# Swapped probability tiles carried to their partitions wave by wave through DRAM, instead of group by group within SBUF

### What does this kernel compute?

```python
# layer 0, per graph: x [512, 384], adj [512, 512]
scores = einsum('bqhd,bkhd->bhqk', x @ Wq.T, x @ Wk.T) * 384 ** -0.5 + (adj + adj)
p = softmax(where(row_nonzero, scores, -inf)); p = nan_to_num(p)
x = layernorm(x + einsum('bhqk,bkhd->bqhd', p, x @ Wv.T + bv) @ Wo.T + bo)
# layer 1
scores = einsum('bhqd,bhkd->bhqk', x @ Wq + bq, x @ Wk + bk) / sqrt(32) + beta * adj
p = softmax(where(adj > 0, scores, -9e15))
x = layernorm(x + einsum('bhqk,bhkd->bhqd', p, x @ Wv + bv))
```

### What was edited?

Before, when the 8 swapped slots of a group were there, 16 transfers of 32 partitions each carried them, 2 MB in all. Now each wave goes by itself: one write of 128 partitions (512 KB) to the DRAM tensor `passing`, and, once that has landed, four reads of it (128 KB each) into 128 partitions of `moved_probs`. The reads of a wave are issued behind the write of the next one; those of a group's last wave wait for their own write. `moved_probs` has two buffers and `swapped` one, each divided by waves. The places of the weight loads and adjacency loads between the moves change with it.

```diff
@@ -163,9 +163,9 @@
     return 2 * half + ((h < SWAPPED) if swapped else (h >= SWAPPED))
 
 
-def row_of(h, half):
-
-    return GH * half + (h + SWAPPED) % GH
+def wave_of(unit, g, w):
+
+    return C * nth_group(unit, g) + w
 
 
 def swaps_until(unit, t):
@@ -223,9 +223,10 @@
         minus_s = sb("minus_s", [HELD, GH, N])
         probs = minus_s
         turned_probs = sb("turned_probs", [2, C, GH, 2, P])
-        moved_probs = sb("moved_probs", [C, 2 * GH, C, HD])
-        swapped = sb("swapped", [2, C, 2 * GH, C, HD])
-        late_probs = swapped[:, nth_group(LAST, G - 1) % 2].rearrange("p k r c q -> p (k r c q)")\
+        moved_probs = sb("moved_probs", [2, C, C, SWAPPED, C, HD])
+        swapped = sb("swapped", [C, C, SWAPPED, C, HD])
+        passing = nc.dram_tensor("passing", (2 * C, P, SWAPPED * C * P), F32)
+        late_probs = swapped[:].rearrange("p w k r c q -> p (w k r c q)")\
             .rearrange("p (c h e q) -> p c h e q", c=C, h=GH, e=2)
         minus_max = sb("minus_max", [RING, 2, GH])
         sums = sb("sums", [RING, 2, GH])
@@ -263,6 +264,7 @@
         turned_out = signal("turned_out", SLOTS_OF_UNIT // 2)
         turned_out_dve = signal("turned_out_dve", 0, 0)
         swap_out = signal("swap_out", SLOTS_OF_UNIT // 2)
+        passed = [signal(f"passed{i}") for i in range(2)]
         moved = [signal(f"moved{i}") for i in range(2)]
         o_ready, o_out = signal("o_ready", BLOCKS), signal("o_out", BLOCKS)
         inverting = signal("inverting", 3 * BLOCKS, 0)
@@ -465,19 +467,27 @@
                         sp.wait_ge(normed.sem, normed.at(unit, 1))
                     sp.dma_start(out[unit.graph, P * c:P * c + P], x_rows[:, unit.graph, c]).then_inc(stored.sem, DMA)
 
-            def move_group(unit, g):
+            def move_wave(unit, g, w):
 
                 if not moves(unit, g):
                     return
-                parity = nth_group(unit, g) % 2
-                sp.wait_ge(swap_out.sem, swap_out.at(unit, 2 * GH * (g + 1)))
-                if o_ready.begun(unit, 2 * g):
-                    sp.wait_ge(o_ready.sem, o_ready.at(unit, 2 * g))
+                n, place_in_dram = nth_group(unit, g), passing[wave_of(unit, g, w) % (2 * C)]
+                sp.wait_ge(swap_out.sem, swap_out.at(unit, SWAPPED * (C * g + w + 1)))
+                if w == 0 and n >= 2:
+                    sp.wait_ge(o_ready.sem, 2 * (n - 1))
+                sp.dma_start(place_in_dram, swapped[:, w].rearrange("p k r c q -> p (k r c q)"))                    .then_inc(passed[w % 2].sem, DMA)
+                if w:
+                    fetch_wave(unit, g, w - 1)
+                if w == C - 1:
+                    fetch_wave(unit, g, w)
+
+            def fetch_wave(unit, g, w):
+
+                n, place_in_dram = nth_group(unit, g), passing[wave_of(unit, g, w) % (2 * C)]
+                sp.wait_ge(passed[w % 2].sem, DMA * (wave_of(unit, g, w) // 2 + 1))
                 for a in range(C):
-                    for kq in range(C):
-                        sp.dma_start(moved_probs[HD * kq:HD * kq + HD, a].rearrange("p r c q -> p (r c q)"),
-                                     swapped[HD * a:HD * a + HD, parity, kq].rearrange("p r c q -> p (r c q)"))\
-                            .then_inc(moved[parity].sem, DMA)
+                    sp.dma_start(moved_probs[:, n % 2, w, a].rearrange("p r c q -> p (r c q)"),
+                                 place_in_dram[HD * a:HD * a + HD].rearrange("x (k e) -> k x e", k=C))                        .then_inc(moved[n % 2].sem, DMA)
 
             def unit(own, post, nxt):
                 starting = post is None
@@ -486,31 +496,42 @@
                     sp.wait_ge(w_pool_out.sem, 1)
                     sp.wait_ge(first_lo_out.sem, 1)
                     load_weight(5)
-                if starting:
+                    for w in range(2):
+                        move_wave(own, 0, w)
                     sp.wait_ge(v_placed.sem, v_placed.at(own, G))
                     sp.dma_start(xT_next_raw, features(x_turned[1])).then_inc(xT_next_loaded.sem, DMA)
+                else:
+                    move_wave(post, G - 1, C - 1)
+                    for w in range(2):
+                        move_wave(own, 0, w)
                 if switching:
                     sp.wait_ge(bias_out.sem, bias_out.at(own, C))
                     load_raw_weight(6)
                 elif nxt is not None:
                     load_adj(nxt, 0)
-                if not starting:
-                    move_group(post, G - 1)
-                move_group(own, 0)
+                for w in range(2, C):
+                    move_wave(own, 0, w)
+                if switching:
+                    load_raw_weight(7)
+                for w in range(2):
+                    move_wave(own, 1, w)
                 if starting:
                     sp.wait_ge(w_pool_out.sem, 3)
                     load_xin(1)
                     load_vectors()
                 if switching:
-                    load_raw_weight(7)
                     load_raw_weight(8)
-                move_group(own, 1)
+                for w in range(2, C):
+                    move_wave(own, 1, w)
                 if post is not None and post.layer:
                     store(post)
+                move_wave(own, G - 1, 0)
+                if switching:
+                    sp.wait_ge(w_pool_out.sem, 6)
+                    load_adj(nxt, 0)
+                for w in range(1, C - 1):
+                    move_wave(own, G - 1, w)
                 if nxt is not None:
-                    if switching:
-                        sp.wait_ge(w_pool_out.sem, 6)
-                        load_adj(nxt, 0)
                     load_adj(nxt, 1)
 
             first = Unit(0, 0)
@@ -829,11 +850,12 @@
 
                 n = nth_group(unit, g)
                 pe.wait_ge(moved[n % 2].sem, C * C * DMA * (n // 2 + 1))
+                of = moved_probs[:, n % 2].rearrange("p (e s) a r c q -> p s r c e a q", e=2)
                 for kc in range(C):
                     for h in range(GH):
-                        of = moved_probs[:].rearrange("p a (e r) c q -> p e r c a q", e=2)
-                        mm = pe.matmul(sum_at(unit, g, h)[:, :, chunk_of(h, 0, True)], value(nth_group(unit, g), kc, h),
-                                       of[:, :, row_of(h, 0), kc], start=(kc == 0), stop=(kc == C - 1))
+                        chunk = chunk_of(h, 0, True)
+                        mm = pe.matmul(sum_at(unit, g, h)[:, :, chunk], value(n, kc, h), of[:, chunk, h % SWAPPED, kc],
+                                       start=(kc == 0), stop=(kc == C - 1))
                 mm.then_inc(o_ready.sem, 1)
 
             def weigh_late(unit, wave):
@@ -943,8 +965,8 @@
                 b, g, half, c, h = place(t)
                 late = t % GH < SWAPPED
                 if late:
-                    n = nth_group(unit, g)
-                    act.wait_ge(moved[n % 2].sem, C * C * DMA * (n // 2))
+                    for wave_parity in range(2):
+                        act.wait_ge(passed[wave_parity].sem, DMA * (wave_of(unit, g, 0) // 2))
                 elif o_ready.begun(unit, 2 * g - 3):
                     act.wait_ge(o_ready.sem, o_ready.at(unit, 2 * g - 3))
                 act.wait_ge(turned.sem, turned.at(unit, turns_until(unit, t + 1)))
@@ -1061,11 +1083,11 @@
 
             def swap(unit, t):
                 _, g, half, c, h = place(t)
-                n = nth_group(unit, g)
-                if t % (C * GH) == 0 and n >= 2:
-                    dve.wait_ge(moved[n % 2].sem, C * C * DMA * (n // 2))
+                w = 2 * half + c
+                if t % GH == 0 and nth_group(unit, g):
+                    dve.wait_ge(passed[w % 2].sem, DMA * ((wave_of(unit, g, w) - C) // 2 + 1))
                 dve.wait_ge(expd.sem, expd.at(unit, t + 1))
-                dve.transpose(swapped[:, n % 2, :, row_of(h, half)].rearrange("p k c q -> p c k q"),
+                dve.transpose(swapped[:, w, :, h % SWAPPED].rearrange("p k c q -> p c k q"),
                               probs[:, t // GH % HELD, t % GH, :].rearrange("p (c k q) -> p c k q", c=C, k=C))\
                     .then_inc(swap_out.sem, 1)
 
@@ -1075,7 +1097,8 @@
                 late = t % GH < SWAPPED
                 n = nth_group(unit, g)
                 if late:
-                    dve.wait_ge(moved[n % 2].sem, C * C * DMA * (n // 2))
+                    for wave_parity in range(2):
+                        dve.wait_ge(passed[wave_parity].sem, DMA * (wave_of(unit, g, 0) // 2))
                 else:
                     dve.wait_ge(o_ready.sem, o_ready.at(unit, 2 * g - 3))
                 dve.wait_ge(turned.sem, turned.at(unit, turns_until(unit, t + 1)))
```

### Where does the old version spend its time?

The page is one execution under the profiler, slowest core; times in us unless marked ns, Lnnn a source line. Parts: engine busy times, 40 slices in busy tenths (PEclk is TensorE's granted clock), DMA queues, the critical chain, the costliest instruction groups (busy, mean ns, idle before and its releaser), DMA issues.

```text
span 307.4 us, 6469 instructions; the slowest of 8 cores (302.6 to 307.4 us)
## 1 busy us (share of the span) xinstructions
PE 281.1 (91%) x2180; PEld 187.9 (61%) x2180; DVE 239.6 (78%) x647; ACT 227.3 (74%) x554; POOL 105.3 (34%) x80
## 2 busy tenths in 40 slices
PE   7889998999999989679999798999899999989990
PEld 7658664767665567357676445744676745555670
DVE  1296899975889888985769858689667689999894
ACT  3547879969698975876678959359668799977842
POOL 0392968121177316294328004012213400122031
PEclk9959999999999999989999976899999999999997
DMA  6992197783292580583207728006524705627402
GB/s 138 281 185 97 33 243 172 179 187 108 55 237 63 130 200 26 136 210 74 70 2 159 183 60 210 5 3 155 122 68 101 174 3 119 157 61 181 140 0 102
DMA packets 18688, 37.12 MB, mean 121 GB/s; under 512 B 4320, under 2 KB 10208, under 8 KB 18656
## 3 DMA queue, kind: packets, MB, share of 16 engines
q1 hardware_dynamic: 18656, 36.72, 48.9%
HBM read 12.06 MB, written 1.57 MB: 44 GB/s over the span
## 4 chain that ended last, share of the span: by engine, by line
PE 57%; ACT 11%; DVE 11%; issue 7%; SPq 6%; DMA 5%; POOL 1%; ACTq 0%; DVEq 0%; POOLq 0%
PE ps_work L689 23%; PE ps_s L796 12%; PE ps_work L804 8%; ACT minus_s L938 7%; SPq L478 6%; PE ps_work L835 5%; PE ps_work L823 5%; DVE minus_s L1036 3%; DMA moved_probs<-swapped 3%; ACT turned_probs L952 2%; DVE swapped L1068 2%; DMA turned_probs<-in_x_turned_dram 2%; PE ps_work L853 1%; POOL xT_lo L580 1%; ACT xT_hi L930 1%
## 5 line engine op out<-in xcount | busy, mean ns | idle before, releaser
L938 ACT ACTIVATE minus_s<-minus_s,minus_max 128x512 f32<-128x512 f32 x192 | 137.4, 717 | 39.6 <-DVE minus_max L1036 35.8
L1036 DVE CUSTOM_DVE_ANT_0 minus_s<-ps_s,bias 128x512 f32<-128x512 f32 x192 | 123.1, 683 | 44.1 <-PE ps_s L796 33.4
L796 PE MATMUL ps_s<-k_sb,q_sb 32*128 32x512 f32 x384 | 70.7, 662 | 1.7 <-DVE minus_max L1036 0.9
L804 PE MATMUL ps_work<-ident,minus_s 128*128 128x128 f32 x416 | 60.0, 279 | 6.2 <-ACT minus_s L938 3.4
L804 PEld LDWEIGHTS ps_work<-ident,minus_s 128*128 128x128 f32 x416 | 47.4, 142 | 27.4 <-issue 12.7
L1068 DVE STREAM_TRANSPOSE swapped<-minus_s 128x512 f32<-128x512 f32 x88 | 57.2, 684 | 3.1 <-ACT minus_s L938 3.1
L952 ACT ACTIVATE turned_probs<-ps_work 128x512 f32<-128x512 f32 x91 | 53.2, 585 | 3.5 <-PE ps_work L804 3.4
L796 PEld LDWEIGHTS ps_s<-k_sb,q_sb 32*128 32x128 f32 x384 | 22.1, 190 | 24.6 <-issue 13.5
L938 ACT ACTIVATION_READ_ACCUMULATOR minus_s<-minus_s,minus_max 128x1 f32 x192 | 36.8, 192 | 0.0
L576 POOL TENSOR_SCALAR bias<-raw 128x512 f32<-128x512 f32 x8 | 15.4, 1927 | 31.1 <-DMA raw<-in_adj_dram 19.1
L835 PE MATMUL ps_work<-moved_probs,v_sb 128*32 128x256 f32 x352 | 22.9, 404 | 2.6 <-DMA moved_probs<-swapped 2.6
(11 more groups left out here) (100 smaller groups left out, 353.6 us busy)
## 6 DMA issues: line engine op xcount, KB each, us to landing
moved_probs<-swapped SPq DMA_DIRECT2D x176, 128.0 KB, 2.5
raw<-in_adj_dram SPq DMA_DIRECT2D x7, 512.0 KB, 5.0
x_rows<-in_x_dram SPq DMA_DIRECT2D x2, 768.0 KB, 9.1
out_dram<-x_rows SPq DMA_DIRECT2D x8, 192.0 KB, 1.9
turned_probs<-in_x_turned_dram SPq DMA_DIRECT2D x3, 256.0 KB, 6.1
scratch<-in_x_turned_dram SPq DMA_DIRECT2D x1, 768.0 KB, 6.7
turned_probs<-in_L_gnn_Wv_dram SPq DMA_DIRECT2D x1, 576.0 KB, 9.5
x_rows<-in_L_gnn_Wo_dram SPq DMA_DIRECT2D x1, 576.0 KB, 9.6
```

The source lines that it names most:

```text
L796: pe.matmul(ps_s[:, t % GH, :], q_sb[rows, g, P * c:P * c + P], k_sb[rows, g, :], start=True, stop=True, tile_position=(HD * h, 0)).then_i ...
L804: mm = pe.transpose(to[:, P * kc:P * kc + P], probs[:, t // GH % HELD, t % GH, P * kc:P * kc + P], ident[:])
L938: act.activation(probs[:, t // GH % HELD, t % GH, :], minus_s[:, t // GH % HELD, t % GH, :], ACT.Exp, bias=minus_max[:, b % RING, c, h:h + ...
L1036: dve.tensor_tensor_reduce(minus_s[:, t // GH % HELD, t % GH, :], ps_s[:, t % GH, :], bias[:, 2 * half + c, :], -1.0, BIG, ALU.add, ALU.mi ...
```

### How fast was the old version?

| what | value |
|---|---|
| time, median of 3 runs | 307.6 us (307.07 to 307.7) |
| time of the profiled execution | 309.31 us |
| span of its slowest core, core 3 | 307.4 us (all: 302.6 to 307.4) |
| PE busy | 281.1 us (91%) |
| DVE busy | 239.6 us (78%) |
| ACT busy | 227.3 us (74%) |
| DMA: data moved, share of 16 engines' time | 36.72 MB, 48.9% |
| transfers `moved_probs<-swapped` | 176 of 128 KB, median 2.5 us from issue to landing |
| transfers `raw<-in_adj_dram` of 512 KB | 7, median 5.0 us |
| PE waits for `moved_probs<-swapped` | 2.6 us in 2 waits, the longest 2.1 us |
| `weigh_turned`, 352 matmuls | 382 ns each in the mean |
| `weigh_moved`, 352 matmuls | 404 ns each in the mean |

### What was predicted before the run?

The prediction took TensorE to bound the kernel, busy for 281.1 of 307.4 us. Its terms gave 307.6 - 5 saved + 3 lost = 305.6 us; it predicted 305.3 us, range 301 to 309.5.

### Did it help?

The kernel takes 417.9 us (median of 4 runs, 417.26 to 419.28) where the kernel before takes 307.65 beside it: 1.358 times as long (95% interval 1.353 to 1.362). Times and ratios leave out executions that one die made longer by running at a lowered clock, as happens with any kernel, and where no others were seen, the spans of the remaining cores are given.

The account below looks back on a forecast made before the run.

Parts of the forecast that it names:

- its own sum: Whole kernel: 307.6 us, less 5 us saved, plus 3 us lost at two unit ends, gives 305.6 us.
- the time of a transfer by its bytes: After the last swap: a 512 KB write estimated at 3 to 4 us, a read at 2.5 us like a move.
- The issue of a read: After the last swap, four issues of 0.6 us each stand between the write and the last read.
- The path from a last wave's write to the weighing: After the last swap: one write, four issues and a read, some 9 us instead of 14.7.
- The traffic: Whole kernel: traffic rises from 36.7 to about 59 MB; named as counting against the change.
- The gain of 5 us: Start of unit (1,0): the wait and most of the slow clock behind it go, 5 us saved.
- The wait of 2.08 us: Start of unit (1,0): TensorE's one wait for moves there, 2.08 of 2.6 us in all, goes.
- 1.7 us in the weighing: Start of unit (1,0): the weighing took 3.59 us, elsewhere 1.9; 1.7 us of it is saved.
- half of the slow clock: Behind the wait in unit (1,0): granted clock 0.79 for 22 us cost 4.3 us, perhaps half of it saved.
- The late loads: At two unit ends: the second adjacency load lands near 236, not 229.08, delaying VectorE's bias; 1 to 2 us each, 3 us.
- The rival: Late bias stalls VectorE 3 us twice, TensorE's clock falls, doubled traffic stretches landings on all cores: 311 us; slower 0.31.

### Why was the prediction wrong?

The forecast was 305.3 us, faster by 2.3 (its own sum gives 305.6); the kernel takes 417.9, slower by 110.

**The main cause.** Each read from DRAM into 128 partitions has an outermost dimension of 4, the four target blocks, and runs on 4 of the 16 DMA engines. The trace shows it as a plateau: while reads alone move data, a DMA share of 0.2 to 0.3 and 89 GB/s, beside 365 to 451 GB/s for a write. 16 such reads take about 23.6 us (128 KB at 89 GB/s is 1.47 us), and a group of four waves took 23.3 us before; with writes and landings it takes 33.1 now, and this recurs in every group: 98 of the 108 us lie there. With the same reads cut so that each fills one block of 32 partitions, and nothing else changed, the kernel took 315 us. The sharpest proof is a pair that differs in a gap of 256 bytes behind every 32 rows of the DRAM tensor: without it a read is 128 rows with one stride, and the kernel takes 319.9 us; with it the outermost dimension is 4, and it takes 424.9. Those two kernels also differ by 12 small packets a read, 16 engines less 4. The Trainium skill states this rule ("DMA: Bandwidth & Descriptors", section "Why a DMA increments its semaphore by 16 and not by 1"): a transfer gets the largest number of engines, up to 16, that divides the slowest dimension of size over 1 on both sides. The trace agrees, 0.2 to 0.3 of the share for a dimension of 4. The same page's "Rules for kernel authors" adds that a dimension whose size is a multiple of 16, ideally the 128 partitions, should stand outermost. The runs agree: with 32 rows outermost in each read the kernel took 315 us, with 128 rows 319.9.

**The step that failed: the time of a transfer by its bytes.** The prediction took a read of 128 KB to land in 2.5 us, because a move of 128 KB did, and a write in 3 to 4. But that move has 32 partitions outermost, and the read 4 blocks: four reads of a wave share four engines and need 5.9 us there (4 x 1.47), and the last of them landed 9.08 us after its issue. The issue of a read was put at 0.6 us; its median is 1.01 us in the trace, and it stretches to 3.2 when the queue is full. A write has all engines, but stands behind slow reads: 8.4 us to landing, and 4.4 with the reads cut by blocks of 32 partitions. The path from a last wave's write to the weighing was put at 9 us; at the end of unit (1,0)'s first group the write went out at 246.15 and the tiles were used at 267.36, 21.2 us. The kernel after, from the chain of waits:

```profile
246.15 9.10 DMA passing<-swapped
...
258.24 9.08 DMA moved_probs<-passing
...
267.36 3.64 PE ps_work L857 x32
```

The second row of the three is the last read's landing. It shares its four engines with the reads issued before it, and with the write issued behind it at 259.62, whose data brings the DMA share to about 0.9 for a quarter of those 9.08 us.

**The traffic.** That it would rise from 36.7 to about 59 MB was right (59.8), and it wasn't what cost 110 us: with the reads on 16 engines all of it passes in 315 us, at a share of 66.8%. The sum put the traffic at nothing; up to the 7 us that this kernel stays above the kernel before could be its price, less what the late loads below hold. What the forecast did not do is ask how many engines it would spread over.

**The gain of 5 us was one core's.** The wait of 2.08 us at the start of unit (1,0), 1.7 us in the weighing behind it and half of the slow clock were counted as saved, from the profile of one core. In the kernel before, with the adjacency load alone moved behind the moves, that core did lose its wait, its weighing took 1.93 us instead of 3.59 and its clock in that stretch was 0.92 instead of 0.79, yet the kernel took 307.9 us, 0.9997 of before. The seven other cores of the kernel before had waits for moves of 0.3 to 1.3 us at most and a weighing of 1.93 us, so they had little to give back, and the slowest core sets the time. A clock of 0.84 in the same stretch is also there without such a wait: on core 4 before, and on the slowest core of the kernel with the load moved.

**The late loads.** A loss of 3 us through a later adjacency load was forecast at the ends of two units, by VectorE's bias. The mechanism was real, most of the loss was elsewhere: with the reads by blocks of 32 partitions, VectorE waited 2.2 us for the bias at one unit end on the slowest core, but in unit (0,1) TensorE waited 4.6 to 7.2 us on seven of the eight cores for GpSimd, whose bias steps had come late. Moving this load and a late weight load forward brought that kernel from 315 to 313.5 us, and the median core span from 310.9 to 307.6; the rest above the kernel before (1.0144 times, 303.3) is not explained.

**The rival.** The forecast gave 311 us for the case that it came out slower, by late bias, a falling clock and stretched landings. In the kernel after these are effects: VectorE waits 31.0 us for the bias and TensorE's granted clock is 0.841 on the slowest core (0.960 before), and it is busy for 308.0 us instead of 281.1. Both follow from the four busy engines, since both are all but gone when only the cut of the reads changes (2.2 us; 0.952; 281.3 us).

### What carries over to other kernels?

Before pricing a transfer by its bytes, write down the outermost dimension of both sides as the instruction will carry it: a rearrange that puts a block index of 4 in front gives up three quarters of the DMA engines, and a row with the same bytes is no price for it. In a profile a flat DMA share of a quarter while a queue is full is the sign, even where the mean share has fallen. In a single in-order queue, ask of each load whose place changes which engine needs it next; and read a wait on all cores before counting it as a gain.

### What was unexpected of the hardware?

- A gap of 256 bytes in DRAM, with nothing else changed, made a kernel 105 us slower (319.9 to 424.9), since it kept the 4 blocks and the 32 rows of a read from being one dimension of 128.
- Transfers that use all 16 engines are held up by ones that use four: the write of 512 KB took 8.4 us to land and an adjacency load 9.1, against 4.4 and 6.1 us with the reads on all engines.
- Pieces of 1 KB from DRAM were no obstacle: on 16 engines they moved at 232 GB/s from 49.5 to 52 us, more than the mean of 210 GB/s from 210 to 217 us in the kernel before, where pieces of 4 KB moved within SBUF.
- In the kernel before with one load put back, TensorE's granted clock from 178 to 200 us was 0.84 on two cores, 0.92 on four and 1.00 on two, although TensorE had been busy for 15.00 of the 15.00 us ahead of that stretch on all eight.
